# Final sums by accumulating transposes on TensorE, with a new order of the first splits, loads and queue entries

**Profile.** The page is one execution under the profiler, slowest core; times in us unless marked ns, Lnnn a source line. Parts: engine busy times, 40 slices in busy tenths (PEclk is TensorE's granted clock), DMA queues, the critical chain, the costliest instruction groups (busy, mean ns, idle before and its releaser), DMA issues.

```text
span 1218.7 us, 25043 instructions
## 1 busy us (share of the span) xinstructions
PE 1095.7 (90%) x8215; PEld 788.9 (65%) x8215; DVE 750.2 (62%) x2101; ACT 740.0 (61%) x1312; POOL 610.7 (50%) x583
## 2 busy tenths in 40 slices
PE   4299999999999999999899899999999988999980
PEld 3176667665666666676667666666666557999980
DVE  7676567685657665766767576667655463333336
ACT  2377677876766676668667777777777511333330
POOL 5355246547534863675376558626242221444445
PEclk8589999998989999999999999999989999999995
DMA  9899998998898999998998999999976352666646
GB/s 254 206 304 269 307 304 248 287 311 253 238 301 248 284 264 302 279 261 264 320 292 245 291 292 282 264 310 277 306 236 173 84 157 60 201 207 207 202 149 211
DMA packets 372044, 303.14 MB, mean 249 GB/s; under 512 B 26845, under 2 KB 360222, under 8 KB 371774
## 3 DMA queue, kind: packets, MB, share of 16 engines
q1 hardware_dynamic: 360896, 288.00, 82.2%
q0 software_dynamic: 4544, 9.38, 2.1%
q10 hardware_dynamic: 6478, 4.17, 1.2%
HBM read 202.56 MB, written 100.92 MB: 249 GB/s over the span
## 4 chain that ended last, share of the span: by engine, by line
PE 64%; DVE 11%; DMA 8%; SPq 5%; issue 4%; ACT 4%; POOL 3%; DVEq 0%; POOLq 0%
PE ps L511 39%; PE ps L612 13%; PE ps L514 9%; DMA winp<-skewed 6%; DVE score L1194 2%; POOL expert_rows L1049 2%; ACT pT L870 1%; DVE stage L1183 1%; ACT score L876 1%; DMA pT<-expert_rows 1%; POOL x_pair L998 1%; ACT L901 1%; ACT L899 1%; SPq L372 1%; PE ps L787 1%
## 5 line engine op out<-in xcount | busy, mean ns | idle before, releaser
L1006 POOL TENSOR_TENSOR mask_t<-mask_sb,D_sb 128x512 f32<-128x512 f32 x256 | 265.6, 1048 | 355.9 <-DVE stage L1183 355.8
L1194 DVE CUSTOM_DVE_ANT_0 score<-ps,winc 128x512 f32<-128x512 f32 x512 | 332.8, 686 | 127.8 <-PE ps L514 122.7
L870 ACT ACTIVATE pT<-ps 128x512 f32<-128x512 f32 x512 | 278.7, 595 | 208.1 <-PE ps L612 201.6
L876 ACT ACTIVATE score<-score,low 128x512 f32<-128x512 f32 x512 | 341.5, 720 | 16.4 <-DVE low L1194 16.1
L612 PE MATMUL ps<-id_sb,score 128*128 128x128 f32 x2048 | 281.3, 282 | 9.9 <-ACT pT L870 9.9
L612 PEld LDWEIGHTS ps<-id_sb,score 128*128 128x128 f32 x2048 | 231.9, 144 | 21.0 <-issue 10.4
L514 PE MATMUL ps<-id_sb,winp 128*128 128x128 f32 (+1 forms) x1024 | 235.8, 288 | 0.0
L1183 DVE TENSOR_TENSOR stage<-ps,mask_t 128x512 f32<-128x512 f32 x256 | 176.0, 688 | 77.8 <-PE ps L511 64.1
L511 PE MATMUL ps<-k_rows,q_rows 73*128 73x320 bf16 (+3 forms) x1024 | 202.4, 279 | 16.0 <-DMA winp<-skewed 15.7
L514 PEld LDWEIGHTS ps<-id_sb,winp 128*128 128x128 f32 (+1 forms) x1024 | 137.5, 142 | 70.7 <-issue 29.6
L511 PE MATMUL ps<-pT 128*128 128x128 f32 (+1 forms) x940 | 160.9, 328 | 6.9 <-DMA pT<-in_wpq 6.1
(11 more groups left out here) (197 smaller groups left out, 989.3 us busy)
## 6 DMA issues: line engine op xcount, KB each, us to landing
skewed<-stage SPq DMA_DIRECT2D x256, 256.0 KB, 4.1
winc<-skewed SPq DMA_DIRECT2D x128, 512.0 KB, 5.3
winp<-skewed SPq DMA_DIRECT2D x128, 512.0 KB, 6.5
pT<-in_w_cat SPq DMA_DIRECT2D x39, 576.0 KB, 4.0
k_rows<-parts SPq DMA_DIRECT2D x64, 168.0 KB
q_rows<-parts SPq DMA_DIRECT2D x32, 192.0 KB
parts<-part SPq DMA_DIRECT2D x14, 384.0 KB
pT<-expert_rows SPq DMA_DIRECT2D x39, 130.0 KB, 2.2
```

What stands on the lines that cost most here:

```text
L870: act.activation(pT[:, u % NPT, :, i * P:(i + 1) * P], ps[:, PT_BANK + o % 2, :].rearrange("p (n q) -> p n q", n=NB), ACT.Copy).then_inc(p ...
L876: act.activation(score[:, o % NS, :], score[:, o % NS, :], ACT.Exp, scale=-1.0, bias=low[:, o % NS:o % NS + 1]).then_inc(exps, 1)
L1006: pool.tensor_tensor(mask_t[:, 2 * (u % 2) + k, :, :], mask_sb[:, :].unsqueeze(1).to_broadcast([P, NB, P]), D_sb[:, n % 2, k, :, h].unsque ...
L1194: dve.tensor_tensor_reduce(score[:, o % NS, :], ps[:, S_BANK + o % 3, :], winc[:, w0:w0 + T], -1.0, 3.0e38, ALU.add, ALU.min, low[:, o % N ...
```

**Timings so far.**

- time of the profiled execution: 1220.55 us
- its span in the profile: 1218.7 us
- PE busy: 1095.7 us (90%)
- VectorE busy: 750.2 us (62%)
- ScalarE busy: 740.0 us (61%)
- GpSimd busy: 610.7 us (50%)
- chain of waits: PE, VectorE, DMA, queue of SyncE: 64%, 11%, 8%, 5%
- granted clock of TensorE, 40:52 us / 63.4:80 / 80:120: 0.50 / 0.84 / 1.00
- granted clock of TensorE, 1183.6:1190 us / 1190:1219: 0.86 / 0.50
- PE busy, 1183.6:1190 us / 1190:1219: 1.58 us / 0.00 us
- share of the DMA engines, 80:120 us / 1190:1219: 1.00 / 0.64

**Computes.**

```python
mod = (silu(c) @ wmod).reshape(8, 6, 1, -1)
sa, ca, ga, sb, cb, gb = (mod[:, i] for i in range(6))
ga, gb = (sign(g) * maximum(abs(g), 0.25) for g in (ga, gb))    # sign(0) is +1
h = layernorm(x) * (1 + ca) + sa
x = x + ga * attention(h)          # 16 heads of 8, scores = QK + c2p + p2c, softmax, @V, @Wo
h = layernorm(x) * (1 + cb) + sb
shared = ffn(h, shared_gate, shared_up, shared_down)
routed = sum over e of ffn(h, expert_gate[e], expert_up[e], expert_down[e]) * comb[:, e]
out = x + gb * (shared + routed)
```

**Patch.** The final sums: TensorE transposes both loaded results of a token into one PSUM bank, the second accumulating on the first; ScalarE copies the bank out with the gate as its per-partition scale; TensorE transposes it back, and VectorE adds `base(b)` from PSUM. Two banks for each direction. GpSimd and the three elementwise steps of VectorE have no part in it any more. In the setup VectorE, instead of GpSimd, splits batch 0's end columns, between its own splits, and each part is written as soon as it is made. Ten loads leave the place ahead of `stack(0)` for slot -5; TensorE and VectorE wait for them at slot 0. In every slot with a stack, the stack is issued behind `write_skewed`.

```diff
@@ SyncE
-            sp.wait_ge(e_parts, 1)
             for i in range(3):
+                first_ends(sp, i)          # waits for part i alone
                 write_ends(sp, i, 0)
-            for dst, src in ((w_in[:, 3, :], wo), (gw_sb[:, :], gate_w), ...
+            def later_loads():             # the ten loads, as they were
+                ...
@@ slot(u) of SyncE
-                if (u + 7) % QG == 0 and 0 <= (u + 7) // QG < NG:
-                    stack((u + 7) // QG)
+                if u == -5:
+                    later_loads()
...
                 if 0 <= u + LEAD < NH:
                     write_skewed(u + LEAD, 0)
                     write_skewed(u + LEAD, 1)
+                if (u + 7) % QG == 0 and 0 <= (u + 7) // QG < NG:
+                    stack((u + 7) // QG)
@@ end of SyncE
-            for b in STORE_ORDER:
-                if b in POOL_SUMS:
-                    sp.wait_ge(y_pool, POOL_SUMS.index(b) + 1)
-                else:
-                    sp.wait_ge(y_dve, DVE_SUMS.index(b) + 1)
+            for b in range(B):
+                sp.wait_ge(y_dve, b + 1)
                 sp.dma_start(out[b].rearrange("(n p) c -> p n c", p=P), y_out[b]).then_inc(stored, 16)
@@ TensorE
-            pe.wait_ge(loads, 16 * LOADS)
             for u in range(-H, NH + 3):
+                if u == 0:
+                    pe.wait_ge(loads, 16 * LOADS)
                 slot(u)
...
+            def sum_pairs(b):
+                pe.wait_ge(back_in[b], 16)
+                if b >= 2:
+                    pe.wait_ge(y_scaled, b - 1)
+                for t in range(NB):
+                    o = ps[:, Y_BANK + b % 2, t * P:(t + 1) * P]
+                    turn(o, back[b][:, 0, t, :], id_sb[:, :], True, False)
+                    last = turn(o, back[b][:, 1, t, :], id_sb[:, :], False, True)
+                last.then_inc(y_summed, 1)
+
+            def turn_back(b):
+                pe.wait_ge(y_scaled, b + 1)
+                if b >= 2:
+                    pe.wait_ge(y_dve, b - 1)
+                for t in range(NB):
+                    last = pe.transpose(ps[:, OUT_BANK + b % 2, t * P:(t + 1) * P], y_cols[b % 2][:, t * P:(t + 1) * P], id_sb[:, :])
+                last.then_inc(y_turned, 1)
+
+            sum_pairs(0)
+            for b in range(B):
+                if b + 1 < B:
+                    sum_pairs(b + 1)
+                turn_back(b)
@@ ScalarE, last
+            for b in range(B):
+                act.wait_ge(y_summed, b + 1)
+                if b >= 2:
+                    act.wait_ge(y_turned, b - 1)
+                act.activation(y_cols[b % 2], ps[:, Y_BANK + b % 2, :], ACT.Copy, scale=mods[:, b, 5:6]).then_inc(y_scaled, 1)
@@ GpSimd
-            pool.wait_ge(tab_out, 16 * 6)
-            split_ends(0)
...
-            for b in POOL_SUMS:
-                ...
@@ VectorE, setup
+            def first_end_part(i):
+                dve.tensor_copy(e_part[i][:, :, :], e_f[:, :, :]).then_inc(end_parts0 if i < 2 else e_parts, 1)
+                if i < 2:
+                    dve.wait_ge(end_parts0, i + 1)
+                    link(dve.tensor_tensor(e_f[:, :, :], e_f[:, :, :], e_part[i][:, :, :], ALU.subtract))
...
             end_rows(0)
+            dve.wait_ge(aux_read, read_count("ends", 0))
+            dve.wait_ge(tab_out, 16 * 6)
+            first_end_part(0)
             first_part(1, 1)
             first_rest(1, 1)
+            first_end_part(1)
             first_part(1, 2)
+            first_end_part(2)
@@ VectorE, last
-            for b in DVE_SUMS:
-                y = y_out[b]
-                dve.wait_ge(back_in[b], 16)
-                link(dve.tensor_tensor(y, back[b][:, 0, :, :], back[b][:, 1, :, :], ALU.add))
-                link(dve.tensor_tensor(y, y, gb_rows[:, b, :].unsqueeze(1).to_broadcast([P, NB, C]), ALU.mult))
-                dve.tensor_tensor(y, y, base(b), ALU.add).then_inc(y_dve, 1)
+            for b in range(B):
+                dve.wait_ge(y_turned, b + 1)
+                dve.tensor_tensor(y_out[b], ps[:, OUT_BANK + b % 2, :].rearrange("p (n c) -> p n c", n=NB), base(b),
+                                  ALU.add).then_inc(y_dve, 1)
```

More of the change, by code:

```diff
@@ L57 @@
 THR = B * T // TR + 1
-POOL_SUMS = [2, 5, 7]
-DVE_SUMS = [0, 1, 3, 4, 6]
-STORE_ORDER = [0, 2, 1, 3, 5, 4, 7, 6]
+Y_BANK, OUT_BANK = 0, 2
 S_BANK, PT_BANK, PV_BANK, RAW, AUX = 0, 3, 5, 6, 7
@@ L239, in adaln_layer @@
             pvc[:, :], qk[:, 0, :], qk[:, 1, :], hT[:, :], x_pair[:, 0, :], x_pair[:, 1, :])] + [ctx_sb[:, :, :], x_res[:, :, :]]
+        y_cols = [sil_t[i][:, 0:T] for i in range(2)]
         hid_s = [winp_flat[:, f * T:(f + 1) * T] for f in range(NF)], [x_pair[:, 0, :], x_pair[:, 1, :], hT[:, :]]
@@ L254, in adaln_layer @@
         setup_pe, setup_act, chain = sem("setup_pe"), sem("setup_act"), sem("chain")
-        zero_set, gaps_zeroed = sem("zero_set"), sem("gaps_zeroed")
+        zero_set, gaps_zeroed, end_parts0 = sem("zero_set"), sem("gaps_zeroed"), sem("end_parts0")
         tab_parts, tab_out, tab_in = sem("tab_parts"), sem("tab_out"), sem("tab_in")
@@ L285, in adaln_layer @@
         back_in = [sem(f"back_in{i}") for i in range(B)]
-        stored, y_dve, y_pool = sem("stored"), sem("y_dve"), sem("y_pool")
+        stored, y_dve = sem("stored"), sem("y_dve")
+        y_summed, y_scaled, y_turned = sem("y_summed"), sem("y_scaled"), sem("y_turned")
         LOADS = 7
@@ L314, in write_ends, with first_ends @@
             return eng.dma_start(dst, e_part[i][:, k, :]).then_inc(parts_out, 16)
+        def first_ends(eng, i):
+            if i < 2:
+                eng.wait_ge(end_parts0, i + 1)
+            else:
+                eng.wait_ge(e_parts, 1)
         block = ctx.enter_context(nc.Block())
@@ L339, in _ @@
                 sp.dma_start(tables[k][:, :, :], tab_dram[k].rearrange("(h d) j s -> (d j) h s", d=D)).then_inc(tab_in, 16)
-            sp.wait_ge(e_parts, 1)
             for i in range(3):
+                first_ends(sp, i)
                 write_ends(sp, i, 0)
[L343 to L350, removed]
+            def later_loads():
+                for dst, src in ((w_in[:, 3, :], wo), (gw_sb[:, :], gate_w), (index_sb[:, :], index.partition_broadcast(P)),
+                                 (tri_sb[:, :, :], tri_ones), (dest_sb[:, :, :, :], dest),
+                                 (base_sb[:, :], slot_base.partition_broadcast(P)), (iota_sb[:, :], tile_iota)):
+                    sp.dma_start(dst, src).then_inc(loads, 16)
+                sp.dma_start(thr_sb[:, :], thresholds.partition_broadcast(P)).then_inc(thr_in, 16)
+                sp.dma_start(lower_sb[:, :, :], lower.partition_broadcast(P)).then_inc(thr_in, 16)
+                sp.dma_start(slots_dram[E * REGION:SLOTS_DRAM, :].rearrange("(a b) w -> a (b w)", a=P),
+                             pads[E * TR:PADS * P, :].rearrange("(a b) w -> a (b w)", a=P)).then_inc(dummies_out, 16)
             def load_skewed(u):
@@ L857, in _ @@
             write_parts(act, 1, 2)
-            act.wait_ge(e_parts, 1)
             for i in range(3):
+                first_ends(act, i)
                 write_ends(act, i, 1)
@@ L1386, in _ @@
                 fix_q_rows(g)
-            dve.wait_ge(loads, 16 * LOADS)
             for b in range(1, B - LEAD):
@@ L1390, in _ @@
             for u in range(-H, NH + 3):
+                if u == 0:
+                    dve.wait_ge(loads, 16 * LOADS)
                 slot(u)
```

**Predicted.** The prediction took TensorE, busy for 90% of the span, to bound the kernel. From 1228.6 us it took 2.6 for the tail, 0.5 for the setup and nothing for the heads: about 1225.5 us, range 1213 to 1237.

**After the run.** Slower: a run takes 1.2% more time than it did.

The changed kernel took 1232.58 us (median of 13 executions, 1223.12 to 1241.82), the kernel before 1228.59 us (median of 13, 1210.06 to 1242.98). The ratio is 1.0117, with a 95% interval of 1.0068 to 1.0166: slower, by less than 2%. The ratio leaves out executions more than 1.5% above the fastest of their kernel, and for the kernel before those are 7 of 13; so it is larger than the ratio of the two medians over all executions, 1.0032.

What follows compares the result with a forecast made beforehand.

Steps and rivals of the forecast that it cites:

- The heads: In the slots, stacks behind the writes delay the next skewed load by 3 us, two slots early: nothing, give or take 3 us.
- The tail: At the final sums, first landed pair to last store's issue takes 16.6 us in place of 19.2, 2.6 us less.
- The setup: At the start, an earlier mask addition gains about 2 us, a later-queued first skewed load returns 1 to 2: 0.5 less.
- The way in which it could end slower: Stacks beside skewed loads on full DMA engines make TensorE wait about 1 us for each of 31: about 1257 us; 4%.

**Why the prediction was wrong.**

It forecast 1225.5 us, no change by 2%; measured were 1232.58 us and a ratio of 1.0117. The sum had three terms, and the third, taken as nothing, was the one that decided. In what follows a stack is the six loads that bring the rows of the next four heads from DRAM, a skewed load brings the position scores of one head, and both are issued, with the writes of such scores, by one queue in order.

- **The heads: 0, give or take 3 us.** This is the step that failed. The reasoning was that SyncE's queue has slack and that a skewed load held up by 3 us is needed two slots later. Slack there is on average: between 85 and 1140 us the queue of the kernel before waited 266.8 us for VectorE. For three stacks of four moving them cost next to nothing: with all four of a batch behind the writes the kernel took 1232.58 us, with the one alone 1230.85 in another set of executions, which is within the scatter. But once in every batch the stack follows the 12 writes of the next batch's parts, and there no slack is left: TensorE waits for the skewed load of head 12 in each version. Behind the skewed writes that stack makes the load be issued about 1 us later. The wait of TensorE grew from mostly about 1.6 us to 2.0 to 3.5 us. **This is the main cause of the measured outcome: with this one stack per batch ahead of the writes the changed kernel took 1213.71 us, with this one alone behind them 1230.85 us, on the same chip.** With the order alone changed in the kernel before, it took 1244.55 us against 1227.13.
- **The clock was not in that term.** A microsecond of waiting in each of seven batches would be 7 us at most. Over all eight traces TensorE's idle time in the heads is 1.5 us more with that stack behind (means, 42.6 against 41.1 us), and the same matmuls take 11.1 us more (855.5 against 844.4 us): the granted clock fell from 1.00 to 0.50 at the wait in every batch, 21 of 21, where with the stack ahead it fell in 3 to 6 of seven. That longer waits bring more falls fits all of this, but no run changed the length of the wait alone. The prediction used the clock for the tail and not for the heads.
- **The tail: 2.6 us expected, 6.1 measured** (27.5 to 21.4 us), and about 7.5 where it took 20.0. The mechanism was right and the size off. The prediction put 16.6 us in place of 19.2 from the first landed pair to the last store's issue; it was 14.8 (1203.76 to 1218.59). A batch at the full clock takes TensorE 1.31 us, not 1.5. The clock rose 5.8 us after TensorE began, as reckoned, and 3.0 to 4.0 us after in the three traces in which the tail took 20.0 to 20.1 us. And the end came 2.7 us after the last store's issue, not 4.6, which the prediction had kept. The old tail was slow in part because GpSimd and VectorE were at it together. VectorE's add of two SBUF operands took 0.69 us alone and 1.63 us beside GpSimd:

```profile
1196.29 0.69 DVE L1472 TENSOR_TENSOR pvc<-pvc,stage 128x512 f32<-128x512 f32 x1
...
1198.78 1.59 POOL L1084 TENSOR_TENSOR qk<-qk,winc 128x512 f32<-128x512 f32 x1
1199.28 1.63 DVE L1472 TENSOR_TENSOR qk<-qk,stage 128x512 f32<-128x512 f32 x1
```

  By the Trainium skill, "SBUF — State Buffer", section "Who interferes with whom", such an add contends with GpSimd's reads for a shared pair of ports; the trace agrees, with 1.63 against 0.69 us.
- **The setup: 0.5 us expected, 0.2 us measured at the first exp.** Right, and in the main for the reasons given: the mask addition came 3.4 us earlier (2 expected, since VectorE's statistics ended at 40.98 us and not at about 42), and the order with stack 1 gave back 2.2 us, as the first exp at 57.5 us with the stacks ahead again shows.
- **The way in which it could end slower** was named as stacks next to skewed loads on full DMA engines, priced as 1 us of waiting for each of 31 stacks, 1257 us. That TensorE would wait longer for skewed loads was right. It is about 1 us at seven stacks and not 31, the load was issued later rather than moved more slowly, and the matmuls at half clock behind each wait come on top.

The account closes within its scatter. Tail and setup together, with the old order, gave 1216.27 against 1227.13 us, 10.9 us less. The order alone cost 17.4 us in the kernel before, and its one stack 17.1 us in the changed kernel. 1227.1 - 10.9 + 17 is 1233 us, and 1232.58 was measured. By the ratios it is 0.9911 x 1.0176 = 1.0085, within the interval of the 1.0117 measured. Each of these differences is uncertain by 5 us or more, so the close agreement of the medians is partly luck. The tail's gain was real and was more than given back in the heads.

**What to carry to other kernels.**

A queue with much idle time on average can have none at one place of the loop: before moving issues in it, look for the iteration with the most issues, not at the mean. Where TensorE is close to saturated, price a longer wait not by its own length only but with the matmuls behind it at half clock; a busy time that grows with an unchanged count of matmuls is the sign of it. When a change joins several edits, a gain of 6 to 11 us in one can hide behind a loss of 16 to 17 in another, and undoing one edit at a time tells them apart.

**What the runs showed of the hardware.**

- A short wait can cost more than itself. Waits of 2.0 to 3.5 us at head 12 were followed by a fall of the clock to 0.50 in all 21 batches of the three kernels with that stack behind the writes. Waits of about 1.6 us were followed by one in some batches and not in others, in the same trace. Length alone does not decide: in the trace of the tail alone a wait of 2.47 us just ahead of head 12 was followed by none. What decides was not tested.
- The same matmuls take different times from trace to trace. In the heads of the kernel before, 6735 matmuls kept TensorE busy for 837.5 us, and in the kernel with the new tail alone, whose heads have the same program, 6734 took 850.4 us. The executions scatter to match, with the stacks ahead again from 1202.07 to 1225.84 us.
- Transposes alone raise the clock. In the tail of the changed kernel TensorE does nothing but f32 transposes. Its windows before them, in their first part and behind:

```profile
1199.90:1203.70 3.80, 0.00 (x0) 0.00 (x0) 0.00 (x0) 0.00 (x0) 0.00 (x0) 0.50 0.70 204
1203.70:1209.50 5.80, 5.74 (x27) 5.75 (x28) 0.69 (x1) 1.38 (x2) 0.00 (x0) 0.50 1.03 420
1209.50:1217.80 8.30, 7.96 (x71) 7.51 (x69) 4.15 (x6) 4.13 (x6) 0.00 (x0) 1.00 0.91 298
```

  The Trainium skill, "TensorE: Matmul & The Clock Gate", section "Part 4: PE-mode transpose", says of transposes that "HAM K=8/8 doesn't engage" for them. Here the clock went from 0.50 to 1.00 after 5.74 us of them, in three other traces after 3 to 4 us, and eight took 1.04 us in place of 1.77; the measurement decides.
- The same eight issues in another order took 1 us longer on SyncE's queue (9.3 to 9.4 us from the store of x1 to the load in place of 8.3 to 8.5).
